# Expert attention with the image loop written out and the causal masks held in the 32-bit type

## The diff under test

The tile that holds the identity and the two masks gets the type float32r in place of bf16, so that both operands of the mask matmuls are of that type. On all five engines the hardware loop over the images between the first and the last (on SyncE from the third) becomes a Python loop: the instructions of every image stand in the stream one after another.

```diff
-        masks = st.sb("masks", [P, 3, 2, P], BF16)
+        masks = st.sb("masks", [P, 3, 2, P], F32R)
...
-            with sp.Fori(2, B - 1) as b:
+            for b in range(2, B - 1):
                 body(b, True, False)
...
-            with pe.Fori(1, B - 1) as b:
+            for b in range(1, B - 1):
                 body(b, False, False, (NH - 1, b - 1, EXTRA_ITEMS[3, 22]))
...
-            with act.Fori(1, B - 1) as b:
+            for b in range(1, B - 1):
                 body(b, False, False)
...
-            with dve.Fori(1, B - 1) as b:
+            for b in range(1, B - 1):
                 body(b, False, False)
...
-            with pool.Fori(1, B - 1) as b:
+            for b in range(1, B - 1):
                 body(b, False, False)
```

## What the kernel has to compute

```python
def _L1_ffn_ref(x, hl_w, hl_b, wq, wk, wv, gate_w, gate_b, ln_g, ln_b, ...):
    ...                                    # 4 heads of d = 16, 4 experts a head
    q = jnp.einsum('bnsd,neod->bneso', sx, wq)
    k = jnp.einsum('bnsd,nod->bnso', sx, wk)
    v = jnp.einsum('bnsd,nod->bnso', sx, wv)
    causal = jnp.where(jnp.tril(jnp.ones((s, s), bool)), 0.0, -jnp.inf).astype(x.dtype)
    scores = jnp.einsum('bnesd,bntd->bnest', q, k) * d ** 0.5 + causal
    att = jax.nn.softmax(scores, axis=-1)
    qkv = jnp.einsum('bnest,bntd->bnesd', att, v)
    ...
```

## Baseline

| | |
|---|---|
| time, median of 3 runs | 4252.93 us (4213.96 to 4257.23) |
| the profiled execution's own time | 4245.76 us |
| its span | 4243.8 us |
| TensorE matmul (PE) / weight load (PEld) busy | 89% / 49% of the span |
| VectorE (DVE) / ScalarE (ACT) / GpSimd (POOL) busy | 61% / 47% / 20% |
| PE in the chain that ended last | 45% of the span |

### Profiler output for the unedited kernel

The page is one execution under the profiler, slowest core; times in us unless marked ns, Lnnn a source line. Parts: engine busy times, 40 slices in busy tenths (PEclk is TensorE's granted clock), DMA queues, the critical chain, the costliest instruction groups (busy, mean ns, idle before and its releaser), DMA issues.

```text
span 4243.8 us, 78916 instructions
## 1 busy us (share of the span) xinstructions
PE 3780.5 (89%) x29564; PEld 2070.6 (49%) x29564; DVE 2585.3 (61%) x4042; ACT 2013.2 (47%) x2844; POOL 854.8 (20%) x792
## 2 busy tenths in 40 slices
PE   8778789859999976999999999999999999999994
PEld 5367344435555543444445444444444444444442
DVE  0255455544555435777776776776777777777761
ACT  0133444423333322665554664664655665655652
POOL 0022111110111100023212222222232222222214
PEclk9855799969999975999987997998999999999996
DMA  6200000000000002222121221211112211221110
GB/s 250 106 0 0 0 0 0 0 0 1 0 0 0 0 8 38 39 39 42 27 41 29 39 41 30 39 35 36 36 33 41 39 36 35 39 42 35 33 29 5
DMA packets 64309, 132.51 MB, mean 31 GB/s; under 512 B 38233, under 2 KB 38361, under 8 KB 61913
## 3 DMA queue, kind: packets, MB, share of 16 engines
q1 hardware_dynamic: 63979, 127.86, 13.9%
HBM read 38.61 MB, written 4.19 MB: 10 GB/s over the span
## 4 chain that ended last, share of the span: by engine, by line
PE 45%; DVE 6%; ACT 6%; issue 4%; POOL 1%; SPq 0%; DVEq 0%; DMA 0%; ACTq 0%; POOLq 0%
PE exp_ps_o L1659 13%; PE exp_ring L1644 10%; PE exp_ring L1620 8%; PE exp_ring L1632 5%; ACT exp_probs L1836 5%; DVE exp_neg_max L1952 4%; PE exp_ps_m L1690 3%; PE exp_ps_m L1674 1%; PE exp_ps_m L1682 1%; PE exp_ps_m L1746 1%; PE exp_ps_m L1712 1%; PE exp_ps_m L1707 1%; DVE exp_oT L1977 1%; PE exp_ps_m L1722 1%; ACT exp_fT L1871 1%
## 5 line engine op out<-in xcount | busy, mean ns | idle before, releaser
L1952 DVE TENSOR_REDUCE exp_neg_max<-exp_ring 128x2 f32<-128x1024 f32 (+3 forms) x1536 | 1448.4, 955 | 575.4 <-PE exp_ring L1632 431.6
L1836 ACT ACTIVATE exp_probs<-exp_ring 128x1024 f32<-128x1024 f32 (+3 forms) x1536 | 1225.5, 808 | 845.5 <-PE exp_ring L1632 701.4
L1644 PE MATMUL exp_ring<-exp_q,exp_k 49*128 49x512 f32 (+3 forms) x3072 | 738.4, 455 | 59.5 <-issue 31.0
L1620 PE MATMUL exp_ring<-exp_k,exp_q 48*128 48x512 f32 (+3 forms) x3072 | 685.3, 430 | 86.6 <-ACT exp_probs L1836 64.2
L1659 PE MATMUL exp_ps_o<-exp_probs,exp_v 128*32 128x512 f32 (+3 forms) x6144 | 698.7, 528 | 6.3 <-ACT exp_probs L1836 6.2
L1632 PE MATMUL exp_ring<-exp_masks 64*128 64x128 bf16 x8192 | 639.1, 230 | 0.0
L1644 PEld LDWEIGHTS exp_ring<-exp_q,exp_k 49*128 49x128 f32 x3072 | 316.4, 192 | 611.4 <-DVE exp_neg_max L1952 311.2
L1620 PEld LDWEIGHTS exp_ring<-exp_k,exp_q 48*128 48x128 f32 x3072 | 321.5, 197 | 205.8 <-ACT exp_probs L1836 148.5
L1632 PEld LDWEIGHTS exp_ring<-exp_masks 64*128 64x128 bf16 x8192 | 263.5, 100 | 159.3 <-issue 64.5
L1198 DVE TENSOR_REDUCE att_neg_max<-att_ps_s 128x1 f32<-128x1024 f32 x128 | 156.4, 1222 | 139.3 <-PE att_ps_s L1036 138.5
L1060 PE MATMUL att_ps_o<-att_probs,att_v 128*65 128x512 f32 x512 | 238.3, 593 | 0.0
(11 more groups left out here) (297 smaller groups left out, 4769.9 us busy)
## 6 DMA issues: line engine op xcount, KB each, us to landing
tok_x<-x SPq DMA_DIRECT2D x16, 2176.0 KB, 8.4
exp_q<-exp_q_hi SPq DMA_DIRECT2D x512, 64.0 KB, 2.3
exp_k<-exp_k_hi SPq DMA_DIRECT2D x128, 128.0 KB, 2.4
exp_q<-exp_q_lo SPq DMA_DIRECT2D x256, 64.0 KB, 2.3
exp_k<-exp_k_lo SPq DMA_DIRECT2D x128, 64.0 KB, 2.4
exp_live<-exp_sees SPq DMA_DIRECT2D x256, 32.0 KB, 2.0
exp_q<-exp_m_rows SPq DMA_DIRECT2D x256, 4.0 KB
out<-exp_o SPq DMA_DIRECT2D x16, 256.0 KB, 2.4
```

Source lines behind the costliest of these rows:

```text
L1620: last = nc.tensor.matmul(slot[:, e, 0:w], q_in[n][j][64 * e:64 * e + 48, P * qb:P * qb + P], k_in[n][64 * e:64 * e + 48, 512 * c:512 * c ...
L1644: last = nc.tensor.matmul(slot[:, e, 0:w], k_in[n][64 * e:64 * e + 49, P * kb:P * kb + P], q_in[n][j][64 * e:64 * e + 49, q0:q0 + w], star ...
L1836: nc.scalar.activation(probs[:, step % 3, 2 * j:2 * j + 2, 0:w], ring[(2 * p) % 3][:, :, 0:w], ACT.Exp, scale=float(DH) ** 0.5).then_inc(s ...
L1952: nc.vector.tensor_reduce(neg_max[:, c, 2 * j:2 * j + 2, qb], ring[(2 * p + 1) % 3][:, :, 0:w], axis=AX_X, op=ALU.max, negate=True).then_i ...
```

## A guess before measuring

The prediction took TensorE to bound the expert stage and summed 4253 + 410 (mask groups) - 31 (loop turn) - 60 (waits) = 4572 us; it forecast 4570 us, slower, range 4440 to 4670 us.

## Timing with the edit

Run time went up by 3.0%.

The changed kernel took 4371.53 us, median of four runs (4354.06 to 4380.6), against 4252.3 us before: a ratio of 1.0296, 95% interval 1.0227 to 1.0364. The profiled execution has a span of 4374.0 us, 130.2 us more than that of before, at a mean granted TensorE clock of 0.873 where before had 0.895.

What follows compares the result with a forecast made beforehand.

Steps and rivals of the forecast that it cites:

- TensorE sets the pace: Expert stage: mask matmuls run back to back, idle 0.0 us before 8192 of them, so added time mostly reaches the end.
- loads of 128 weight columns get longer with the type: Mask matmuls: a score pair's fixed 0.13 us was taken as its unhidden weight load, which float32r mask groups would also pay.
- A float32r mask group (the four mask matmuls of a diagonal tile) costs like two free-standing score pairs: Diagonal score tiles: a group takes about 0.34 us where it took 0.14, over 2048 groups +410 us.
- The loop's turn is worth 31 us: Ahead of an image's first key tile: writing the loop out removes TensorE's 12 waits for "issue", -31 us.
- Some 60 us of the added work fall into TensorE's waits: Expert stage: added work partly fills the 64.2 us wait for ScalarE's exponentials and shorter waits, about -60 us.
- The other side, 4222 us: Mask groups: wider loads run behind the other half's matmuls, a group stays at 0.14 us, only the turn is saved.

## Afterwards

### Why the prediction was wrong: the direction held, the size did not

The main cause of the outcome is the 32-bit type of the masks. It lengthened the mask groups, and it made TensorE spend more time at the lower of its two clock levels (1.2 and 2.4 GHz); the written-out loop took its turns away and gave a part of the time at the lower level back. On balance the change brought +82 us of longer mask groups, +81 us of lower clock and -33 us of loop turns: +130 us, the difference of the two profiled spans (4243.8 and 4374.0 us). By medians it cost 119 us, a ratio of 1.0296 (1.0227 to 1.0364). The three terms are worked out by charging 0.37 us for each us at the lower clock ("corrected" below means a span without that charge), so that they add up by construction. The 81 us are a balance of type and loop: the time at the lower clock was 891 us before, 784 with the loop written out alone, 1111 with both changes, and 1287 in the fastest execution with the masks' type changed alone. With the type alone the kernel took 4490.8 us against 4231.2 before, and with the loop alone 4176.9 us, so the type carries the whole loss.

- **TensorE sets the pace, and loads of 128 weight columns get longer with the type.** Right. The four weight loads of a mask group span 0.31 us where they spanned 0.12, the mask matmuls still have no idle time before them, and at full clock TensorE issues 1904 matmuls in 200 us where it issued 1969. The Trainium skill's page "TensorE: Matmul & The Clock Gate", section "Weight-path perf modes — Fast Weight Load (FWL) and DoubleRow", says that the fast weight load is on for 128 weights of a type other than FP32; the trace agrees if float32r counts as FP32, of which the page says nothing, with single mask loads of 187 ns in float32r and 96 ns in bf16 (medians at full clock).
- **A float32r mask group (the four mask matmuls of a diagonal tile) costs like two free-standing score pairs (the two matmuls of a score tile), 0.20 us more, over 2048 groups +410 us.** Wrong; this is the step that failed. The direct cost was 82 us, taken as the changed kernel less the kernel with the loop written out alone, both corrected (3963 - 3881): 0.04 us a group. The prediction took every load as not hidden, and added it to the stream: 0.18 us a pair, 0.34 us a group. The trace shows a group's loads starting 0.12 us before its first matmul, while the score pair of 256 columns ahead of it is still running. Shortening the first load of each group to 32 columns, alone, left a group behind a score pair of 512 columns at 0.18 us and saved only 16 us. Shortening the first stream of each group to 32 columns left it at 0.17 us at full clock, so the stream is not what it costs. Even with no score pair in front the predicted price was not reached: a second mask group behind the first cost 0.20 us in float32r, not 0.34, and 0.08 in bf16, so 0.12 us more for the type and not 0.20. There the loads set the pace and the streams run within their time. The Trainium skill's page "TensorE: Matmul & The Clock Gate", section "LDWEIGHTS (loading the stationary operand)", gives columns / 1.2 ns, an estimate of 107 ns for 128 columns or 0.21 us for the two loads in a row; the second float32r group agrees with 0.21 us in the timeline, though the record of a single load lasts 187 ns.
- **The loop's turn is worth 31 us.** Right: with the loop written out alone the corrected saving is 33 us, and on float32r masks 30 us (3993 - 3963). The loop gave back some time at the lower clock as well, which the prediction didn't count.
- **Some 60 us of the added work fall into TensorE's waits.** Too much: the largest of them, for ScalarE's exponentials, fell from 64.2 to 43.6 us, so 21 us, and that is already in the 82.
- **The clock was left out.** The prediction charged every us at full clock. Time at the lower level grew from 891 to 1111 us, and a us there costs 0.37 us by the changed kernel's own windows (1550 matmuls in 164 us at a granted clock of 1.00, 1240 at 0.73): 81 us. That it is the type and not the written-out loop: with the loop alone the clock was 0.892 to 0.915 in four executions, with the type alone 0.829 to 0.856, and in the kernel before, run beside them, 0.891 to 0.914. So the direction didn't rest on the clock: the direct terms alone make +49 us, 1.2%. The time came as near as it did partly because this missing term made up for some of the oversized one.
- **The other side, 4222 us, if the loads were hidden behind the other half's matmuls.** It was half right in its mechanism: much of the load is hidden, though behind the score pair ahead and not behind the other half. What remains of it, and the clock, kept the kernel slower.

What sets when the clock falls is not settled by these runs; they show only that time at the lower clock grew wherever float32r mask loads were added or the streams between them were cut. Nor did any run shorten the second load of a group alone; that it makes up the 0.04 us is read from the timelines.

### What to carry to other kernels

Price a longer weight load by what streams just ahead of it: here float32r cost 0.05 us a group more than bf16 behind a score pair of 256 to 512 columns, 0.08 behind one of 128, and 0.12 behind another mask group. Where TensorE runs small matmuls, add up the time at the lower clock in both profiles before explaining a difference, and compare kernels by a stretch that has the same granted clock. Keep constant operands of small matmuls, such as masks and an identity, in bf16 when their values allow it, and write out a loop whose turn stops the engine that sets the pace.

### What the runs showed of the hardware that was not expected

The clock answers to the kernel strongly. Cutting the streamed columns of half the float32r mask matmuls from 128 to 32, which is less work, made the kernel some 1000 us slower than with the full streams: the clock stood at 0.51 over 500 us of its expert stage. Adding a second bf16 mask group to every diagonal tile, which is more work, raised the mean clock to 0.914 to 0.925, where the kernel before, run beside it, had 0.887 to 0.917: the second groups added 159 us with the clock taken off (0.37 us for each us at the lower level), and 64 of them came back with 173 us less time at that level (656 us against a median of 829, times 0.37).

What the engine did before a fall can be seen in the steps; that this caused the fall no run shows. In the kernel before, TensorE's timeline at the turn of the loop:

```profile
2112.13 0.50 PE L1644 MATMUL exp_ring<-exp_q,exp_k 49*128 49x512 f32 x2 [2.48 <-issue]
...
2113.10 1.68 PE L1659 MATMUL exp_ps_o<-exp_probs,exp_v 128*32 128x512 f32 x8
2114.71 1.97 PE L1746 MATMUL exp_ps_m<-exp_wx,exp_xs 128*128 128x128 f32 x8
```

The engine stood for 2.48 us; the clock falls at 2113.42 us, and eight matmuls of 512 columns started a us after the stand take 1.61 us to the next start, where they take 0.99 at full clock (2240.42 to 2241.41 below). In the changed kernel, without a turn, a fall comes behind small matmuls:

```profile
2240.42 1.06 PE L1659 MATMUL exp_ps_o<-exp_probs,exp_v 128*32 128x512 f32 x8
2241.41 2.00 PE L1712 MATMUL exp_ps_m<-f,exp_hx 65*128 65x64 f32 x16
2243.34 0.33 PE L1644 MATMUL exp_ring<-exp_q,exp_k 49*128 49x128 f32 x2
...
2244.19 1.48 PE L1690 MATMUL exp_ps_m<-f,exp_oT 128*128 128x84 f32 x8
2245.60 0.69 PE L1644 MATMUL exp_ring<-exp_q,exp_k 49*128 49x384 f32 x2
2246.09 0.52 PE L1632 MATMUL exp_ring<-exp_masks 64*128 64x128 f32 x4
2246.41 0.73 PE L1620 MATMUL exp_ring<-exp_k,exp_q 48*128 48x512 f32 x2
```

Ahead of it stand sixteen matmuls of 64 columns, two score pairs of 128 columns and two float32r mask groups, with no wait among them; the clock falls at 2244.80 us, and from 2246.09 a mask group takes 0.32 us to the next start, where it takes 0.18 at full clock. Writing out the loop was worth more beside float32r masks than beside bf16 ones: the time at the lower level fell from between 1287 and 1563 us to between 1053 and 1130, over four executions of each, where with bf16 masks its median fell from 854 to 793.

The loads of the two types also start at different times. In the kernel before, the loads of a bf16 mask group start with its first matmul (3005.44 and 3005.45 us; 4 ns apart in the median over the groups at full clock), so nothing of them runs behind the score pair. In the changed kernel the float32r loads start well ahead of the matmul (3002.49 and 3002.61 us; 0.12 us in the median, up to 0.23 behind the widest pairs). That fits loads of twice the length costing so little more; what makes the loads start earlier no run shows.
